# Loading each token's expert rows by rank, the lower three ahead of the end, with half of the sums on TensorE

## What was changed

Each of k = 3, 2, 1 is now one load of one row for every token (2 MB in pieces of 1 KB). It waits until the last tile of expert 28, 29 or 30 is stored: a token's lowest expert is at most number 28, its next at most 29, its next at most 30. ScalarE counts tiles whose scatter has landed in the semaphore `settled`, at the place where it waited for them already. Row k = 0 is loaded in four pieces of 512 KB when all 95 tiles are settled. VectorE adds the rows of groups 0 and 1 to `X`; for groups 2 and 3 TensorE sums the four rows in PSUM, by products with the identity, 512 columns at a time, and VectorE adds each sum to `X`.

```diff
+            v.tensor_copy(ends[0:1, :], end_tile[0:1, NE - TOP:NE - 1])
...
-        four = wgu[:, 0:NG * GT * TOP * D].rearrange("p (g n k d) -> p g n k d", g=NG, n=GT, k=TOP)
+        four = wgu[:, 0:NT * TOP * D].rearrange("p (k n d) -> p k n d", k=TOP, n=NT)
+        ON_PE = NG // 2 * GT
...
                 if i >= NY:
                     act.wait_ge(scattered[i % NY], 16 * (i // NY))
+                    act.sem_inc(settled, 1)
...
+            for i in range(NTILE, NTILE + NY):
+                act.wait_ge(scattered[i % NY], 16 * (i // NY))
+                act.sem_inc(settled, 1)
...
-            for g in range(NG):
-                tiles = X[:, g * GT:(g + 1) * GT, :]
-                dve.wait_ge(four_loaded[g], 16)
-                for k in range(TOP):
-                    nc.vector.tensor_tensor(tiles, tiles, four[:, g, :, k, :], ALU.add).then_inc(added, 1)
-                    dve.wait_ge(added, g * TOP + k + 1)
+            n = 0
+            for k in reversed(range(TOP)):
+                if k:
+                    dve.wait_ge(row_loaded[k], 16)
+                for g in range(NG // 2):
+                    tiles = slice(g * GT, (g + 1) * GT)
+                    if k == 0:
+                        dve.wait_ge(last_loaded[g], 16)
+                    if k < TOP - 1:
+                        dve.wait_ge(added, n - NG // 2 + 1)
+                    ins = nc.vector.tensor_tensor(X[:, tiles, :], X[:, tiles, :], four[:, k, tiles, :], ALU.add)
+                    n += 1
+                    ins.then_inc(added if k else group_done, 1)
+            for m in range(NT - ON_PE >> 1):
+                tiles = slice(ON_PE + 2 * m, ON_PE + 2 * m + 2)
+                dve.wait_ge(summed, m + 1)
+                nc.vector.tensor_tensor(X[:, tiles, :], X[:, tiles, :], ps[:, m, :].rearrange("p (n d) -> p n d", n=2), ALU.add).then_inc(group_done, 1)
...
+            for k in reversed(range(TOP)):
+                if k:
+                    pe.wait_ge(row_loaded[k], 16)
+                for m in range(NT - ON_PE >> 1):
+                    n = ON_PE + 2 * m
+                    if k == 0:
+                        pe.wait_ge(last_loaded[n // GT], 16)
+                    last = nc.tensor.matmul(ps[:, m, :], ident[:, :], four[:, k, n:n + 2, :].rearrange("p n d -> p (n d)"),
+                                            start=k == TOP - 1, stop=k == 0)
+                    if k == 0:
+                        last.then_inc(summed, 1)
...
-            for b in range(NY):
-                sp.wait_ge(scattered[b], 16 * ((NTILE - b + NY - 1) // NY))
-
-            def load(g):
-                sp.dma_start(four[:, g], pairs[g * GW * TOP:(g + 1) * GW * TOP, :].rearrange("(n p k) d -> p n k d", p=P, k=TOP)) \
-                    .then_inc(four_loaded[g], 16)
-
-            for g in range(NG):
-                load(g)
-            for g in range(NG):
-                sp.wait_ge(added, (g + 1) * TOP)
+            all_rows = pairs[0:PAIRS, :].rearrange("(n p k) d -> p n k d", p=P, k=TOP)
+            for k in reversed(range(1, TOP)):
+                done = sp.value_load(ends[0:1, TOP - 1 - k:TOP - k], min_val=1, max_val=NTILE)
+                sp.wait_ge(settled, done)
+                sp.dma_start(four[:, k], all_rows[:, :, k, :]).then_inc(row_loaded[k], 16)
+            sp.wait_ge(settled, NTILE)
+            for g in (0, 2, 1, 3):
+                tiles = slice(g * GT, (g + 1) * GT)
+                sp.dma_start(four[:, 0, tiles], all_rows[:, tiles, 0, :]).then_inc(last_loaded[g], 16)
+            for n, g in enumerate((0, 1, 2, 3)):
+                sp.wait_ge(group_done, (1, 2, 4, 6)[n])
                 sp.dma_start(out[g * GW:(g + 1) * GW, :].rearrange("(n p) d -> p n d", p=P), X[:, g * GT:(g + 1) * GT, :]).then_inc(stored, 16)
```

More of the change, by code:

```diff
@@ L50 @@
 WD_CHUNK = 3 * D
+NY = 4
 NTILE = (T * TOP + NE * (P - 1)) // P
@@ L1353, in phase_experts, with phase_route @@
         offsets = sb("offsets", [1, 2, NTP], I32)
-        phase_route(nc, t, X, ident, mv, rstd, ps, wgu, wd, first_tile, end_tile, from_row, to_row, offsets, rows)
-        phase_tiles(nc, X, ident, ps, wgu, wd, first_tile, end_tile, from_row, to_row, offsets, rows, pairs, out)
-def phase_route(nc, t, X, ident, mv, rstd, ps, wgu, wd, first_tile, end_tile, from_row, to_row, offsets, rows):
+        ends = sb("ends", [1, TOP - 1], I32)
+        phase_route(nc, t, X, ident, mv, rstd, ps, wgu, wd, first_tile, end_tile, from_row, to_row, offsets, ends, rows)
+        phase_tiles(nc, X, ident, ps, wgu, wd, first_tile, end_tile, from_row, to_row, offsets, ends, rows, pairs, out)
+def phase_route(nc, t, X, ident, mv, rstd, ps, wgu, wd, first_tile, end_tile, from_row, to_row, offsets, ends, rows):
     NS = NT * TOP
@@ L1632, in _, with phase_tiles @@
             nc.tensor.matmul(ps[0:1, 3, NTP:2 * NTP], at_wd[:, :], ident[:, 0:NTP], start=True, stop=True).then_inc(offsets_mm, 1)
-def phase_tiles(nc, X, ident, ps, wgu, wd, first_tile, end_tile, from_row, to_row, offsets, rows, pairs, out):
-    NX, NY, NW = 9, 4, 3
+def phase_tiles(nc, X, ident, ps, wgu, wd, first_tile, end_tile, from_row, to_row, offsets, ends, rows, pairs, out):
+    NX, NW = 9, 3
     ctx = ExitStack()
@@ L1657, in phase_tiles @@
             "a_turned", "aT_ready", "y_mm", "own_ready", "gain_ready", "y_ready"))
-        four_loaded, added, stored = [sem(f"four_loaded{g}") for g in range(NG)], sem("added"), sem("stored")
+        row_loaded = [sem(f"row_loaded{k}") for k in range(TOP)]
+        last_loaded = [sem(f"last_loaded{g}") for g in range(NG)]
+        added, summed, settled, group_done, stored = sem("added"), sem("summed"), sem("settled"), sem("group_done"), sem("stored")
         block = ctx.enter_context(nc.Block())
```

## The program it belongs to

```python
x = x + cross_attention(layernorm(x), ctx)      # 2048 tokens x 256
x = x + self_attention(layernorm(x))
h = layernorm(x)                                # rows h, T = 2048
w, sel = top_4_of_32_experts(h)                 # 4 weights and 4 experts for each token
for each token t, for each of its 4 experts e:
    c = e // 2                                  # each pair of experts has a common extra chunk
    x[t] += w[t,e] * (silu(h Wg[e]) * (h Wu[e])) @ Wd[e]
    x[t] += 0.05 * w[t,e] * (silu(h cWg[c]) * (h cWu[c])) @ cWd[c]
```

## Where the time went without the edit

| | |
|---|---|
| time, median of 3 | 1155.31 us |
| the profiled execution: its own time | 1158.19 us |
| the profiled execution: its span | 1156.5 us |
| mean granted TensorE clock | 0.926 |
| busy: TensorE, VectorE, ScalarE, GpSimd | 88%, 57%, 43%, 34% |
| HBM read, written | 67.79 MB, 16.97 MB |

### One profiled run, no edit

The page is one execution under the profiler, slowest core; times in us unless marked ns, Lnnn a source line. Parts: engine busy times, 40 slices in busy tenths (PEclk is TensorE's granted clock), DMA queues, the critical chain, the costliest instruction groups (busy, mean ns, idle before and its releaser), DMA issues. The chain is left out here.

```text
span 1156.5 us, 32264 instructions
## 1 busy us (share of the span) xinstructions
PE 1012.6 (88%) x11844; PEld 826.0 (71%) x11844; DVE 662.9 (57%) x1913; ACT 494.6 (43%) x1050; POOL 389.8 (34%) x474
## 2 busy tenths in 40 slices
PE   3699999999999995799999999866879999999970
PEld 2588778777787784678888888766846666666650
DVE  5557777777777776454544554646933333333326
ACT  4566566556565654333332333321124444444430
POOL 1144443344443440421010000000047767677630
PEclk9899999999999996899999999875579999999995
DMA  5032222222222211100000000049223333333329
GB/s 175 6 68 59 55 53 57 65 56 51 57 58 64 50 37 49 40 1 1 1 2 1 0 0 1 1 147 425 93 67 101 103 98 102 96 104 100 100 68 351
DMA packets 84147, 85.71 MB, mean 74 GB/s; under 512 B 44784, under 2 KB 74928, under 8 KB 83440
## 3 DMA queue, kind: packets, MB, share of 16 engines
q1 hardware_dynamic: 74128, 57.74, 16.7%
q0 software_dynamic: 9120, 26.47, 7.7%
q10 hardware_dynamic: 832, 0.59, 0.2%
HBM read 67.79 MB, written 16.97 MB: 73 GB/s over the span
## 5 line engine op out<-in xcount | busy, mean ns | idle before, releaser
L1769 PE MATMUL ps<-wgu,xT_e 128*128 x380 | 160.0, 544 | 0.3 <-issue 0.3
L1730 DVE COPY aT<-ps 128x256 f32<-128x256 f32 x95 | 40.3, 424 | 163.2 <-PE ps L1778 163.2
L1671 POOL DMA_INDIRECT xg<-token_rows,from_row x95 | 92.2, 970 | 107.5 <-POOLq L1365 77.3
L1676 POOL DMA_INDIRECT pair_rows<-y,to_row x95 | 93.7, 986 | 60.1 <-ACT y L1704 58.0
L662 ACT ACTIVATE probs<-ps,nmax 128x257 f32<-128x257 f32 x256 | 106.6, 473 | 3.0 <-DVE nmax L723 3.0
L1769 PEld LDWEIGHTS ps<-wgu,xT_e 128*128 128x128 f32 x380 | 72.4, 191 | 41.2 <-issue 36.4
L846 PE MATMUL ps<-ch,wkv_h 128*128 128x258 f32 x256 | 77.9, 304 | 25.5 <-DVE pT L730 21.2
L603 POOL TENSOR_TENSOR cl<-craw,ch 128x514 fp32r<-128x514 f32 x64 | 76.2, 1190 | 70.6 <-ACT ch L651 70.5
L1787 PE MATMUL ps<-wd,aT 128*128 x380 | 97.8, 380 | 0.4 <-ACT y L1704 0.4
L723 DVE TENSOR_REDUCE nmax<-ps 128x2 f32<-128x514 f32 x128 | 87.4, 684 | 6.6 <-PE ps L867 6.6
L1278 PE MATMUL ps<-sWo_hi,o_h 128*128 128x256 f32 x256 | 75.7, 296 | 3.9 <-DVE o_l L1147 3.9
(11 more groups left out here) (265 smaller groups left out, 2572.5 us busy)
## 6 DMA issues: line engine op xcount, KB each, us to landing
craw<-in_ctxT SPq DMA_DIRECT2D x64, 257.0 KB, 2.8
wgu<-in_eGU SPq DMA_DIRECT2D x4, 2560.0 KB, 17.0
wgu<-pair_rows SPq DMA_DIRECT2D x4, 2048.0 KB, 14.8
wd<-in_eWd SPq DMA_DIRECT2D x1, 6144.0 KB, 34.0
vl<-vlast_scratch SPq DMA_DIRECT2D x256, 8.0 KB, 1.6
sraw<-in_sWqkv SPq DMA_DIRECT2D x16, 192.0 KB, 2.5
resid<-in_x SPq DMA_DIRECT2D x4, 512.0 KB, 9.8
self_wraw<-in_sWo SPq DMA_DIRECT2D x2, 1024.0 KB, 8.9
```

Source lines behind the costliest of these rows:

```text
L1671: nc.gpsimd.indirect_dma_start(out=xg[b][:, :], out_offset=None, in_=rows, in_offset=bass.IndirectOffsetOnAxis(ap=from_row[:, i:i + 1], ax ...
L1676: nc.gpsimd.indirect_dma_start(out=pairs, out_offset=bass.IndirectOffsetOnAxis(ap=to_row[:, i:i + 1], axis=0), in_=y[i % NY][:, :], in_off ...
L1769: last = nc.tensor.matmul(ps[:, i % 2, 0:2 * UW], xT[:, i % NW, c * P:(c + 1) * P], wgu[:, bass.ds(at + c * 2 * CW, 2 * UW)], start=c == 0 ...
```

## A guess before measuring

The tail was bound by moving 8 MB, then VectorE, then one store; with 2 MB left, scatter 1124.8, rows 1133.3, sums 1135.0, addition and store 1139.2, waits 1139.8: span 16.7 us shorter, time 1138.6 us (1135.5 to 1143).

## Measured

The kernel now needs 1.2% less time.

| | before | after |
|---|---|---|
| time, median | 1155.87 us (4 runs, 1155.24 to 1157.48) | 1141.47 us (4 runs, 1141.32 to 1145.76) |
| the profiled execution: its own time | 1158.19 us | 1145.76 us |
| the profiled execution: its span | 1156.5 us | 1144.0 us |
| mean granted TensorE clock | 0.926 | 0.937 |
| busy: TensorE, VectorE, ScalarE, GpSimd | 88%, 57%, 43%, 34% | 90%, 57%, 43%, 34% |

The ratio is 0.9882 with a 95% interval of 0.9857 to 0.9908: 1.2% faster. The profiled execution is the longest of the four after the change; the other three lie between 1141.32 and 1141.53 us.

The account below looks back on a forecast made before the run.

Parts of the forecast that it names:

- The loop does not stall under the early loads: Tile loop: 6 MB can travel during it, at a DMA share of 0.2 to 0.3, with no stall expected.
- The early loads are over tens of us before the loop ends: Tile loop: some 80 tiles are real, 15 padding, so the three early loads should end tens of us before it.
- The loop's share of 0.2 to 0.3: DMA share in the tile loop before the change, where 6 MB of loads were to travel.
- The last scatter lands where it did, near 1124.8 us: Behind the last tile: its scatter lands by 1124.8 us, and only then do the final loads start.
- The 2 MB load takes 8.3 us from the first issue to the last landing: Behind the last scatter: 8.3 us with 1 KB pieces and a ScalarE relay, from 7.9 before; rows there about 1133.3.
- 1133.3: Time in us at which the last group's rows are there, behind the 2 MB load.
- 1139.2: End in us after the last sums, addition and store, before waits between engines, which make it 1139.8.
- Two sums on TensorE cost 1.7 us, the addition 0.7, the last store 3.4: Behind the last rows: two 512-column sums of 0.86 us each to 1135.0, one addition from PSUM, then the last store.
- TensorE's own sixteen sums are a second bound at the same place: TensorE's tail: products end at 1121.2 us, sixteen sums of 0.86 are 13.7 us, giving 1134.9, practically the same as 1135.0.
- 0.7 allowed for waits and the store: End of the span: a last store of 3.4 us, and waits between engines that take 1139.2 to 1139.8 us.

Follow-up runs that it names:

- the first trace: Profiled execution of the changed kernel in its first measurement against the kernel before: own time 1145.76 us, span 1144.0 us; that measurement's ratio 0.9882.
- a second trace of the changed kernel: Changed kernel measured again, unedited, on one chip with the held-back VectorE run: 1142.46 us, ratio 0.988 to the kernel before.

## Afterwards

### Why the prediction was right in direction and range, and 2.9 us too low

The forecast was 1138.6 us (1135.5 to 1143.0) with 0.96 for faster; measured were 1141.47 us, from 1155.87. Of the 2.9 us, 2.3 are the gain, forecast at 16.7 us and measured at 14.4, and 0.6 the time before, which the forecast had as 1155.3. The main cause of the gain is what the forecast named: 6 of the 8 MB that stood between the last scatter and the end now travel under the tile loop. With those three loads put back behind the loop and everything else kept, the kernel took 1.0013 of the time before (0.9997 to 1.003), so the whole gain hangs on them: the rest of the change, the split sums and the 1 KB pieces together, gains nothing without them. Beside them, half of the sums on TensorE is worth nothing: with all sums on VectorE and the early loads kept the ratio was 0.9874 (0.9857 to 0.9891), beside 0.9882 and 0.988 for the changed kernel in two measurements.

Point by point:

- *The loop does not stall under the early loads.* Right. TensorE is busy 240.00 of 240 us between 860 and 1100 us before and after, although the 2 MB loads took 14.0 to 24.9 us each and the DMA share rose from 0.34 to 0.41. The last of them was issued at 1082.5 us, 37 us before TensorE's last products.
- *The early loads are over tens of us before the loop ends.* Not quite, and it cost nothing: the last one landed 24.9 us after its issue, at 1107.4 us, 12 us before TensorE's last products. The loop's share of 0.2 to 0.3 was read as room, but from 1080 to 1100 us the loads brought the DMA share to 1.03 and the loop's scatters landed up to 9.9 us after issue, 3.8 before. A tile takes 2.8 us (scatters start at 1077.70 and 1080.51 us) and there are four buffers `y`, so by an estimate from these numbers a scatter had at most some 11 us before its buffer was needed again. The loop held with little to spare.
- *The last scatter lands where it did, near 1124.8 us.* Wrong, and the largest single miss: 1127.3 us. The forecast took the wait for the last scatter over unchanged from the trace before and overlooked that VectorE, idle there before, now starts its additions at 1119.22 us, while GpSimd still has three scatters to issue. Each of the three took 1.93 to 1.97 us in place of 0.97. With VectorE held back until the last scatter had landed they took 0.97 us again, and with TensorE's sums taken away but VectorE's kept they still took 1.93 to 1.97: VectorE's additions are the cause, not TensorE's sums. With VectorE held back the last scatter lands 2.3 us sooner, measured from the start of TensorE's last products, and the whole kernel took 1139.78 us, with 1142.46 us for the changed kernel on the same chip. That is a ratio to before of 0.9863 (0.9845 to 0.9881) beside 0.988 (0.9863 to 0.9897); in the times alone the two intervals overlap, so what the delay costs the whole kernel is not settled by them; in the traces the scatters do not overlap, and the stretch from TensorE's last products to the end is 21.9 in place of 23.4 us.
- *The 2 MB load takes 8.3 us from the first issue to the last landing.* Too low: 10.2 us in the first trace, and 9.1 to 9.8 us in five other traces with early loads. (1124.8 and 8.3 are 1133.1; the forecast wrote 1133.3 and so allowed 8.5. Its 1139.2 behind the store is likewise 0.1 above its own terms.) It was taken from the 7.9 us of a load whose pieces were 4 KB. Where all 8 MB stood behind the loop in 1 KB rows they moved at 351 GB/s, the 4 KB pieces of before at 412 GB/s; for 2 MB that is 6.0 in place of 5.1 us, so 8.8 us could have been forecast. The rest, 0.3 to 1.4 us, stays open. It is not the first store, which leaves while the last piece is on its way: with all stores held back the load still took 9.7 us, the DMA share was only 0.63 from 3.2 to 1.2 us before the landing, and the ratio rose to 0.9909.
- *Two sums on TensorE cost 1.7 us, the addition 0.7, the last store 3.4.* Nearly right: 2.0 us, or 2.4 us in the first trace, 0.69 us, and 3.3 us. TensorE had stood idle 3.11 us before its last sums in the first trace, and the granted clock was 0.50 (the 1.2 GHz level) from 1139 to 1140 us; in a second trace of the changed kernel it had stood idle 1.42 us and the clock stayed at 1.00.
- *TensorE's own sixteen sums are a second bound at the same place.* It was not reached. The first twelve products ended at 1131.8 us, in time for the forecast's 1133.3, but the rows landed later than forecast, so TensorE waited for them.

Added up for the profiled execution, whose span was forecast at 1139.8 us: 2.5 us for the scatters and the small shift before them, 1.7 for the load, 0.8 for the last sums, less 0.7 allowed for waits and the store, is 1144.1, and measured were 1144.0. The three other executions of that measurement were 4.2 to 4.4 us shorter and have no trace, so where they were shorter stays open; the second trace of the changed kernel is 2.8 us shorter, 1.6 us of it ahead of TensorE's last products and 1.2 us in the tail, where the loads took 9.1 us and the last sums 2.0.

The Trainium skill, page "SBUF — State Buffer", section "Who interferes with whom", says that a VectorE instruction with two inputs in SBUF contends with a GpSimd instruction that reads SBUF. The section "SBUF: two separate sides" of the same page says that the later of the two is blocked for the whole instruction of the other. The first statement agrees with the traces: each of these additions reads the residual and the loaded rows, both in SBUF, a scatter's row numbers `to_row` lie in SBUF too, and the scatters doubled from 0.97 to 1.93 to 1.97 us. On the second the traces leave room: GpSimd lost 0.96 to 1.00 us for each scatter, less than one addition, which fits a wait for one addition as well as a slower pace of its own. VectorE lost nothing that shows, with 6.89 us for six additions beside the scatters and 9.17 us for eight without them, 1.15 us each in both.

### What to carry to other kernels

Work that waits for a whole phase can often begin as soon as the last producer of its part is done; sorting the parts by when they are complete (a token's lowest expert first) took 6 of 8 MB out of the tail for no cost in the loop. When idle engines are filled this way, look at who else is still working on the path: here VectorE's early additions held up GpSimd's last three scatters, which everything else waited for. Starting them some 6 us later brought the last landing 2.3 us forward and the median 2.7 us down on one chip, though the times of the two kernels overlap. Look also at how full the DMA engines get in the stretch that takes the new load, not at the mean of the loop: the share was 1.03 there and scatters took up to 9.9 us to land, which the loop's four buffers just covered. Before splitting a sum over two engines, check by how much the one engine outlasts the data: VectorE alone was done 0.1 us before the last rows landed.

### What the runs showed of the hardware

- GpSimd's indirect-DMA instructions of the last three tiles took 0.97 us with VectorE quiet and 1.93 to 1.97 us while VectorE ran float32 additions of 128x1024 from SBUF (all twelve in four traces). Beside the short VectorE instructions of the tile loop they took at most 1.01 us. From instruction start to landing the last one took 2.41 and 3.40 us, so the delay is in the instruction, not in the transfer behind it.
- At a DMA share of 1.03 (1080 to 1100 us) scatters of 128 rows took a median of 7.4 us from issue to landing, at a share of 0.37, in the kernel before, 2.5 us.
- Loads from DRAM into SBUF in 1 KB pieces at a stride of 4 KB ran at 351 GB/s, in 4 KB pieces at 412 GB/s (413 from 1128 to 1137.5 us, where no store ran beside them).
- TensorE's products of 128x512 with the identity in float32 took 0.87 us each in a row (twelve in 10.46 us) at a granted clock of 1.00.
